# Sines before the row copy on ScalarE, and a last tile in three pieces

## What was changed

ScalarE's list of a step has `sines(t + 3)` and `theta(t + 4)` ahead of `copy_k(t + 2)`, and `decays(t + 3)` behind it; in the first step the decays of tile 2 stand ahead of its sines. In the last tile the down product, the addition to the rows and the store are in three pieces of 512, 256 and 256 columns in three PSUM banks, the turns of hg stand between products, and each piece is stored by two transfers, one issued by SyncE and one by ScalarE.

```diff
--- before.py
+++ after.py
@@ -153,6 +153,12 @@
         k_ps_1 = out_ps[:, 1, 0:HT * P].rearrange("p (h s) -> p h s", h=HT)
 
         conv_0 = [out_ps[:, n, :].rearrange("p (h c b) -> p h c b", h=HT, b=B) for n in range(2)]
+
+
+        ENDS = [(out_ps[:, 0, :], slice(0, HALF)), (out_ps[:, 1, 0:HALF // 2], slice(HALF, HALF + HALF // 2)),
+                (h_ps[:, 0, 0:HALF // 2], slice(HALF + HALF // 2, D))]
+
+        HALVES = [(out_ps[:, half, :], slice(half * HALF, (half + 1) * HALF)) for half in range(2)]
 
         s_par, s_len, s_xt, s_x, s_out, s_t = (sem(n) for n in ("s_par", "s_len", "s_xt", "s_x", "s_out", "s_t"))
         s_w = [sem(f"s_w{i}") for i in range(1 + NC + NE)]
@@ -245,11 +251,9 @@
                 if prep:
                     load_near(t + 2)
                 if last:
-                    for half in range(2):
-                        sp.wait_ge(s_o, 2 * t + half + 1)
-                        columns = slice(half * HALF, (half + 1) * HALF)
-                        for i in range(HT):
-                            sp.dma_start(rows(out, t, i)[:, columns], x_in[i * B:(i + 1) * B, columns]).then_inc(s_out, 16)
+                    for n, (_, columns) in enumerate(ENDS):
+                        sp.wait_ge(s_o, 2 * t + n + 1)
+                        sp.dma_start(rows(out, t, 0)[:, columns], x_in[0:B, columns]).then_inc(s_out, 16)
                 else:
                     sp.wait_ge(s_o, 2 * t + 2)
                     for i in range(HT):
@@ -264,7 +268,7 @@
             step(TILES - 3, table=False)
             step(TILES - 2, prep=False, table=False)
             step(TILES - 1, prep=False, table=False, last=True)
-            sp.wait_ge(s_out, 16 * HT * (TILES + 1))
+            sp.wait_ge(s_out, 16 * HT * (TILES - 1 + len(ENDS)))
 
         @block.gpsimd
         def _(pool):
@@ -403,9 +407,9 @@
                 if first:
                     for i in LATE[6:]:
                         split_weights(i)
+                    decays(2)
                     sines(2)
                     theta(3)
-                    decays(2)
                 if prep:
                     high_out(t + 2)
                     high_in(t + 2)
@@ -414,11 +418,13 @@
                         high_y(t + 1, i)
                 if prep:
                     high_x(t + 2)
-                    copy_k(t + 2)
                 if table:
                     sines(t + 3)
                     if not last_table:
                         theta(t + 4)
+                if prep:
+                    copy_k(t + 2)
+                if table:
                     decays(t + 3)
 
             step(0, first=True)
@@ -429,6 +435,9 @@
             step(TILES - 3, table=False)
             step(TILES - 2, prep=False, table=False)
             step(TILES - 1, conv=False, prep=False, table=False)
+            for n, (_, columns) in enumerate(ENDS):
+                act.wait_ge(s_o, 2 * (TILES - 1) + n + 1)
+                act.dma_start(rows(out, TILES - 1, 1)[:, columns], x_in[B:HT * B, columns]).then_inc(s_out, 16)
 
         @block.vector
         def _(dve):
@@ -737,10 +746,10 @@
                 dve.wait_ge(s_scale, t + 1)
                 dve.wait_ge(s_x, HT * (16 * t + 16))
 
-            def add_rows(t, half):
-                columns = slice(half * HALF, (half + 1) * HALF)
-                dve.wait_ge(s_down, 2 * t + half + 1)
-                dve.scalar_tensor_tensor(out=x_in[:, columns], in0=out_ps[:, half, :], scalar=gate_scale[:, :],
+            def add_rows(t, n, pieces=HALVES):
+                psum, columns = pieces[n]
+                dve.wait_ge(s_down, 2 * t + n + 1)
+                dve.scalar_tensor_tensor(out=x_in[:, columns], in0=psum, scalar=gate_scale[:, :],
                                          in1=x_in[:, columns], op0=ALU.mult, op1=ALU.add).then_inc(s_o, 1)
 
             def first_step():
@@ -772,7 +781,7 @@
                 make_powers(3)
                 add_rows(0, 1)
 
-            def step(t, conv=True, prep=True, table=True, weights=()):
+            def step(t, conv=True, prep=True, table=True, weights=(), last=False):
                 if conv:
                     first_states(t + 1)
                     states(t + 1, range(1, MIDDLE))
@@ -809,6 +818,10 @@
                 if table:
                     arguments(t + 3)
                 scale_of(t)
+                if last:
+                    for n in range(len(ENDS)):
+                        add_rows(t, n, ENDS)
+                    return
                 add_rows(t, 0)
                 if prep:
                     add_skip(t + 2)
@@ -822,7 +835,7 @@
                 step(t)
             step(TILES - 3, table=False)
             step(TILES - 2, prep=False, table=False)
-            step(TILES - 1, conv=False, prep=False, table=False)
+            step(TILES - 1, conv=False, prep=False, table=False, last=True)
 
         @block.tensor
         def _(pe):
@@ -1032,6 +1045,31 @@
                 if prep:
                     feed(t + 2)
 
+            def last_step(t):
+                pe.wait_ge(s_yhi, HT * (t - EXACT) + HT)
+                pe.wait_ge(s_glo, 2 * t)
+                pe.wait_ge(s_ylo, HT * (t - EXACT) + HT)
+                for n, (o, c0, width, _) in enumerate(H_PARTS):
+                    columns = slice(c0, c0 + width)
+                    product_high(o, y_hi, a_hi, a_lo, columns, range(NC), first=True)
+                    if n == 2:
+                        pe.wait_ge(s_hg, 3 * t + 2)
+                        turn_hg((7, 6, 5, 4)).then_inc(s_turn, 1)
+                    product_low(o, y_lo, a_hi, columns, range(NC)).then_inc(s_up, 1)
+                pe.wait_ge(s_ghi, 2 * t + 1)
+                pe.wait_ge(s_o, 2 * t)
+                for n, (o, columns) in enumerate(ENDS):
+                    if n == 1:
+                        pe.wait_ge(s_hg, 3 * t + 3)
+                        turn_hg((3, 2, 1, 0)).then_inc(s_turn, 1)
+                    product_high(o, g_hi, b_hi, b_lo, columns, (4, 5, 6, 7), first=True)
+                pe.wait_ge(s_ghi, 2 * t + 2)
+                for n, (o, columns) in enumerate(ENDS):
+                    product_high(o, g_hi, b_hi, b_lo, columns, (0, 1, 2, 3))
+                    if n == 0:
+                        pe.wait_ge(s_glo, 2 * t + 2)
+                    product_low(o, g_lo, b_hi, columns, (4, 5, 6, 7, 0, 1, 2, 3)).then_inc(s_down, 1)
+
             pe.wait_ge(s_ident, 2)
             pe.wait_ge(s_minus, 3)
             whole_b(0)
@@ -1050,7 +1088,7 @@
                 step(t)
             step(TILES - 3)
             step(TILES - 2, prep=False)
-            step(TILES - 1, conv=False, prep=False)
+            last_step(TILES - 1)
 
 
 # ---- launch: one core; the host only lays the inputs out ----
```

## The program it belongs to

```python
# conditioning: H=64 channels, N=64 states, L=1024, B=64
dt = exp(log_dt); A = -exp(log_A_real) + 1j * A_imag; dtA = A * dt[:, None]
Cs = Cc * (exp(dtA) - 1.0) / A
K = 2.0 * einsum('hn,hnl->hl', Cs, exp(dtA[:, :, None] * arange(L))).real
mask = arange(L) < length[:, None]
u_m = u * mask
y = irfft(rfft(u_m, 2 * L) * rfft(K, 2 * L))[..., :L]     # causal convolution
y = (y + u_m * D[:, None]) * mask
# feed-forward: 64 experts of rank 16, top 16, D=1024
scores = y @ Wr.T
gates = softmax(top 16 of scores), scattered to G
h = einsum('nd,krd->nkr', y, A)
out = x + 2.0 * einsum('nkr,kdr->nd', h * G[:, :, None], B)
```

## Where the time went without the edit

| | |
|---|---|
| median of three runs | 999.04 us |
| profiled execution, its own time | 997.6 us |
| its span in the trace | 995.8 us |
| TensorE matmul busy | 933.1 us (94%), 4772 matmuls |
| TensorE weight load busy | 817.2 us (82%) |
| VectorE busy | 693.2 us (70%) |
| ScalarE busy | 392.7 us (39%) |
| TensorE's idle time before the turns of hg, ended by VectorE's hg | 39.4 us |
| ScalarE's idle time before the row copy, ended by TensorE | 143.5 us |
| chain that ended last | TensorE 43%, VectorE 28%, ScalarE 15%, issue 10% |

### Profiler output for the unedited kernel

The page is one execution under the profiler, slowest core; times in us unless marked ns, Lnnn a source line. Parts: engine busy times, 40 slices in busy tenths (PEclk is TensorE's granted clock), DMA queues, the critical chain, the costliest instruction groups (busy, mean ns, idle before and its releaser), DMA issues.

```text
span 995.8 us, 15699 instructions
## 1 busy us (share of the span) xinstructions
PE 933.1 (94%) x4772; PEld 817.2 (82%) x4772; DVE 693.2 (70%) x2443; ACT 392.7 (39%) x685; POOL 2.0 (0%) x12
## 2 busy tenths in 40 slices
PE   4899799999999999999999999999999999999998
PEld 2566688888888888888888898888898888888897
DVE  7668856876666786666787666687666688667642
ACT  5653334343444334344434344424334433343210
POOL 0000000000000000000000000000000000000000
PEclk9999999999999999999999999999999999999999
DMA  6622322223322223322222332222332222333111
GB/s 211 216 49 48 69 48 47 64 47 68 68 47 47 64 51 64 68 55 42 63 66 47 68 68 40 53 65 47 68 68 47 47 64 47 68 68 68 28 34 52
DMA packets 27983, 63.60 MB, mean 64 GB/s; under 512 B 5184, under 2 KB 13504, under 8 KB 27968
## 3 DMA queue, kind: packets, MB, share of 16 engines
q1 hardware_dynamic: 27696, 63.29, 30.2%
q10 hardware_dynamic: 272, 0.13, 0.0%
HBM read 42.43 MB, written 16.78 MB: 59 GB/s over the span
## 4 chain that ended last, share of the span: by engine, by line
PE 43%; DVE 28%; ACT 15%; issue 10%; DMA 1%; DVEq 1%; ACTq 1%; SPq 0%
PE out_ps L928 18%; DVE z L542 7%; PE out_ps L932 6%; DVE swapped L537 5%; DVE part L535 5%; ACT L314 4%; ACT L308 3%; PE turn_ps L950 3%; DVE x_in L743 2%; ACT decay L314 2%; DVE hg L723 2%; ACT turned L308 2%; ACT args L303 2%; PE h_ps L928 2%; ACT args L304 2%
## 5 line engine op out<-in xcount | busy, mean ns | idle before, releaser
L928 PE MATMUL out_ps<-b_hi,g_hi 128*128 128x512 f32 x512 | 203.1, 397 | 0.2 <-ACT g_hi L401 0.2
L928 PE MATMUL out_ps<-b_lo,g_hi 128*128 128x512 f32 x512 | 201.2, 393 | 0.0
L928 PE MATMUL h_ps<-a_hi,y_hi 128*128 128x384 f32 x480 | 163.3, 340 | 0.0
L928 PE MATMUL h_ps<-a_lo,y_hi 128*128 128x384 f32 x480 | 161.6, 337 | 0.0
L479 DVE TENSOR_TENSOR powers<-turned,decay 128x520 f32<-128x520 f32 x32 | 22.4, 701 | 158.4 <-ACT decay L314 156.8
L932 PE MATMUL out_ps<-b_hi,g_lo 128*128 128x512 f32 x512 | 127.3, 391 | 0.0
L932 PEld LDWEIGHTS out_ps<-b_hi,g_lo 128*128 128x128 f32 x512 | 96.1, 188 | 21.2
L928 PEld LDWEIGHTS out_ps<-b_lo,g_hi 128*128 128x128 f32 x512 | 96.3, 188 | 19.4
L928 PEld LDWEIGHTS out_ps<-b_hi,g_hi 128*128 128x128 f32 x512 | 96.3, 188 | 19.3 <-ACT g_hi L401 0.5
L743 DVE SCALAR_TENSOR_TENSOR x_in<-out_ps,gate_scale,x_in 128x512 f32<-128x512 f32 x64 | 47.9, 748 | 80.1 <-PE out_ps L932 80.0
L542 DVE SCALAR_TENSOR_TENSOR z<-swapped,step_other,part 128x64 f32<-128x64 f32 x384 | 92.5, 282 | 11.4
(11 more groups left out here) (198 smaller groups left out, 1535.7 us busy)
## 6 DMA issues: line engine op xcount, KB each, us to landing
xt_in<-in_xt SPq DMA_DIRECT2D x32, 512.0 KB, 3.3
x_in<-in_x SPq DMA_DIRECT2D x64, 256.0 KB, 3.7
out<-x_in SPq DMA_DIRECT2D x62, 256.0 KB, 3.1
b_in<-in_b_t SPq DMA_DIRECT2D x8, 512.0 KB, 8.5
a_in<-in_a_t SPq DMA_DIRECT2D x8, 512.0 KB, 7.5
t_lo<-k_sb SPq DMA_DIRECT2D x64, 64.0 KB, 5.4
out<-x_in SPq DMA_DIRECT2D x4, 128.0 KB, 2.3
a_in<-in_wr_t SPq DMA_DIRECT2D x1, 256.0 KB, 9.3
```

The lines of the kernel that those rows point to most:

```text
L928: pe.matmul(o, hi[:, c, :], moving[:, c, columns], start=first and c == order[0] and moving is w_hi, stop=False)
```

## Expected

The prediction took TensorE to bound the kernel, with one wait in each steady step. Its sum was 999.0 - 36 (looped steps) - 1 (last tile) = 962 us, 8 times in 10 between 956 and 972.

## Measured

Run time went down by 3.6%.

The changed kernel took 963.9 us (median of four runs, 961.7 to 966.4) against 999.2 us before: a ratio of 0.964, 95% interval 0.962 to 0.967. It is 35 us faster.

The account below looks back on a forecast made before the run.

Parts of the forecast that it names:

- The steady steps: Looped steps, tile 1 to 27: TensorE's wait of about 1.4 us vanishes, 29.55 to 28.16 us; 38 us, taken as 36.
- That it is a floor, not a share: Looped steps: decays 2.4 us earlier exceed TensorE's 1.4 us wait, so it vanishes whole and TensorE's own 28.16 us remain.
- How much earlier the decays come: ScalarE in a steady step: copy starts some 1.3 us later, decays end at 615.7 instead of 618.09, 2.4 us earlier.
- The missing term: First steps: no separate cost was forecast; some 27 steps (tile 1 to 27) were taken to have the same form.
- The slower side: Each step: later copy delays skip addition and near block, states and gates slip 0.3 us; about 1007 us, slower chance 0.03.
- The last tile: Last tile: last VectorE piece falls from 0.75 to 0.4 us, stores start from two queues; 1 us gained.

## Looking back

### Why the prediction was right in its total and wrong in one term

The forecast was 962 us, 956 to 972; measured were 963.9. The main cause of the gain is the one it named: TensorE waited once per steady step for the gated product, behind a chain that started with ScalarE's decays, and earlier decays let it fall back on its own work of 28.16 us a step, where a step had been 29.61.

- **The steady steps.** Forecast: from 29.55 to 28.16 us, 36 to 38 us in all. Right: 29.61 became 28.16, the 24 waits of 28.5 us between 200 and 900 us are gone, and the stretch from step 2 to the last tile fell from 860.0 to 822.4 us, that is 37.5 us. It is 26 steps (3 to 28) and not the 27 forecast: the wait of about 5 us in step 2 stays in both kernels (4.87 and 5.10). 26 times 1.45 is 37.7.
- **That it is a floor, not a share.** Five distances between the start of the row copy and that of the decays were measured:

| kernel | copy to decays, us | step, us |
|---|---|---|
| changed | 1.69 | 28.16 |
| before, with the next arguments behind the decays | 3.65 | 28.16 |
| changed, eight more exponentials | 4.04 | 28.16 |
| before | 5.44 | 29.61 |
| changed, four exponentials, a sine and two table loads more | 5.77 | 29.95 |

Up to about 4.0 us the distance costs nothing; from there the step grows one for one (5.44 - 4.04 = 1.40 against 1.45; 5.77 - 4.04 = 1.73 against 1.79). Of the 3.75 us that the change took off the chain, only the 1.4 down to that corner were worth anything.
- **How much earlier the decays come.** Forecast 2.4 us, measured 3.75, mis-sized. I counted the table load for the sines behind the arguments and so let the copy slip by 1.3 us. But the load needs no arguments: it ran at 561.40, right behind the last instruction before it, while ScalarE waited 1.20 us more for the arguments. The copy did not slip. As the gain is capped by TensorE, this changed nothing in the sum.
- **The missing term, the first steps.** The prediction took the copy's place as harmless in every step. At the end of step 0 it isn't: there VectorE makes the arguments only after the first half of the rows, so the sines wait for them until 74.66, and the copy behind them comes at 76.89 where the row was ready at about 72.6. TensorE's list of step 1 waits for that copy ahead of its whole up product (in the later steps only ahead of its second part), so it stands still for 3.15 us. After that its granted clock is 0.50, 1.2 GHz instead of 2.4, and 16 matmuls take 7.53 us instead of 4.47. The Trainium skill, page "TensorE: Matmul & The Clock Gate", section "What's actually happening", has the array at 1.2 GHz after idleness and at 2.4 GHz after sustained work; this trace agrees with both levels. In the traces this costs 4.2 us up to the start of step 2 (40.75 us from the row's last matmul, against 36.56 before). It is less than the sum of the 3.15 us and the slower matmuls, as a wait of 2.28 us for the gated product later in step 1 falls away behind the delay. With the copy put ahead again in the first two steps alone the stretch was 36.8 us and the kernel took 958.3 us, 5.6 less. The rest of that difference is not shown to be the order's: the trace of the changed kernel lost 2.1 us in a stretch at half clock before 39 us, ahead of the first moved instruction. This is the failed step: a cost of the reordered list that I had looked for in the steady step alone. The end of step 1 was close to a second such wait: the copy there ended at 116.45, 9.9 us after the row, and the second part of the product started at 116.73.
- **The slower side.** I named a late copy that delays the near block and the states by 0.3 us in each step. A late copy did cost, though once and through another reader: TensorE's next product, which the program holds until the row's bank has been copied out.
- **The last tile.** Forecast 1 us. With the last tile as before, the kernel took 963.9 us too; in the traces it is 28.35 against 27.16 us. It divides into 0.3 for the last VectorE piece (0.75 to 0.48), 0.6 from its end to the end of the span (3.28 to 2.65) and 0.3 on TensorE (24.29 to 24.03). The size is right, and too small to be seen in the times.

The sum as measured in the traces: 37.5 + 1.2 - 5.6 = 33.1 us, where the 5.6 us lost ahead of step 2 are 4.2 for the late copy and 2.1 for the stretch at half clock, less 0.7 for the decays of tile 2 that now stand ahead of its sines. The forecast of 37 missed these and stayed in its range because they are small.

A cheaper edit gave more: in the kernel before, moving only the four next-argument instructions behind the decays took 957.5 us, 6.4 us less than the change, since it passes the corner by 0.4 us and leaves the copy where TensorE needs it. In the traces it is 6.9 us ahead: 6.8 of them by the start of step 2 (106.3 against 113.1; 1.6 of these lie before 39 us and aren't the order's), 1.2 from there to the last tile and -1.1 in the last tile.

### What to carry to other kernels

Where an engine waits for a chain, the gain of shortening the chain ends at the length of that wait: read the wait first (here 1.19 us, and 1.45 with what the restart costs), then look for the smallest move that exceeds it. Where an instruction is moved behind others in an in-order list, follow every reader of what it makes, and check the first and last steps separately: their lists on the other engines differ, and here one late copy took back about 4 of 37.5 us. A probe that adds a known delay finds the corner, but only if a second, larger one shows that the time does rise beyond it.

### What the runs showed of the hardware

- ScalarE's table load doesn't wait with its function's operand: in the steady step it was over at 562.68, 1.20 us before the sines could start; at the end of step 1 it was over 10.9 us before them. Where it stands behind a wait of an earlier instruction (the row copy), it can't. A table load was 1.28 us in every row, and the next function started 0.02 us behind it (568.04 after 566.74 + 1.28 in the changed kernel). The Trainium skill, page "ScalarE: Activation LUTs", section "What ACT_TABLE_LOAD costs", adds a drain of about 1.38 us to that 1.28, 2.66 in all for a switch. The rows here don't show it: in the kernel with the next arguments behind the decays, the copy ends at 586.84 and the sine starts at 588.15, 1.31 us with the load between them, so the measurement decides.
- Exponentials of 128x130 in a row cost less than a pair lets expect: eight took 2.46 us, two 0.70.
- 16 matmuls of 128x320 in full float32 took 7.53 us against 4.47: behind 3.15 us without work the clock was at 1.2 GHz from 77.39 to at least 82.00.
- A wait of TensorE cost more than its length: 1.19 us of idle time and a step that is 1.45 longer. Without the wait the four turns start 0.16 us before the up product ends and add 0.44 us behind its end; behind the wait they take their full 0.66.
